# Own banks for the weight foldings, an earlier clearing, powers in batches and tables set by hand

**Trace summary.** The page is one execution under the profiler, slowest core; times in us unless marked ns, Lnnn a source line. Parts: engine busy times, 40 slices in busy tenths (PEclk is TensorE's granted clock), DMA queues, the critical chain, the costliest instruction groups (busy, mean ns, idle before and its releaser), DMA issues. The chain is left out here.

```text
span 1361.9 us, 25636 instructions
## 1 busy us (share of the span) xinstructions
PE 1048.3 (77%) x6866; PEld 823.3 (60%) x6867; DVE 800.3 (59%) x3572; ACT 662.4 (49%) x1855; POOL 899.4 (66%) x937
## 2 busy tenths in 40 slices
PE   5589999999999999998465577767777875288850
PEld 3267777777777777776354455556666664276630
DVE  1577777777777777764567233336787866133422
ACT  2167677777777777776010233226556663122210
POOL 0399889899998998993366133403667777567870
PEclk9799999999999999999555799979999998599985
DMA  3200000000000000000895222211333211289979
GB/s 119 75 17 16 16 16 16 15 15 15 15 15 15 15 8 8 0 2 1 246 300 170 80 82 80 67 57 49 98 95 90 69 24 27 70 201 236 233 139 371
DMA packets 90583, 108.43 MB, mean 80 GB/s; under 512 B 25680, under 2 KB 76424, under 8 KB 90396
## 3 DMA queue, kind: packets, MB, share of 16 engines
q1 hardware_dynamic: 58956, 82.23, 19.2%
q0 software_dynamic: 31568, 25.51, 9.5%
HBM read 59.21 MB, written 57.58 MB: 86 GB/s over the span
## 5 line engine op out<-in xcount | busy, mean ns | idle before, releaser
L476 ACT ACTIVATE pr<-sm,nmax 125x125 f32<-125x125 f32 (+1 forms) x512 | 224.7, 444 | 3.9 <-DVE nmax L620 3.8
L716 POOL TENSOR_TENSOR pr<-pr,rinv 125x250 f32<-125x250 f32 (+1 forms) x256 | 203.3, 816 | 16.7 <-DVE rinv L627 16.7
L704 POOL TENSOR_TENSOR rot<-rot,cst 128x500 f32<-128x500 f32 x128 | 150.7, 1177 | 71.0 <-DVE rot L638 69.5
L1732 POOL DMA_INDIRECT xe<-c_xr,c_rowi x128 | 156.6, 1223 | 44.5 <-issue 43.2
L620 DVE CUSTOM_DVE_ANT_0 sm<-Sp,cst 125x125 f32<-125x125 f32 (+1 forms) x512 | 150.0, 349 | 46.5 <-issue 46.5
L483 ACT COPY prT<-PT 125x750 f32<-125x750 f32 x128 | 100.8, 787 | 128.7 <-PE PT L344 128.7
L344 PEld LDWEIGHTS PT<-cst,pr 125*125 125x125 f32 x768 | 93.3, 188 | 52.3 <-issue 50.8
L344 PE MATMUL PT<-cst,pr 125*125 125x125 f32 x768 | 116.6, 288 | 9.9 <-POOL pr L716 9.6
L335 PE MATMUL Sp<-kT,qT 64*125 64x125 f32 (+1 forms) x1024 | 117.0, 347 | 0.2 <-DVE nmax L620 0.2
L373 PE MATMUL Pj<-wo,oT 128*125 128x256 f32 x768 | 102.8, 283 | 1.4 <-DVE oT L605 1.4
L373 PEld LDWEIGHTS Pj<-wo,oT 128*125 128x125 f32 x768 | 99.0, 188 | 5.7 <-DVE oT L605 1.6
(11 more groups left out here) (268 smaller groups left out, 2515.6 us busy)
## 6 DMA issues: line engine op xcount, KB each, us to landing
xe<-b_zero SPq DMA_DIRECT2D x16, 530.0 KB, 9.3
d_x<-xe SPq DMA_DIRECT2D x32, 265.0 KB, 4.3
d_wgu<-in_L_ffn_w_gate_up_dram SPq DMA_DIRECT2D x32, 256.0 KB, 3.9
xin<-in_x_dram SPq DMA_DIRECT2D x16, 500.0 KB, 3.5
b_xg<-xs SPq DMA_DIRECT2D x39, 128.5 KB, 2.1
acc<-b_zero SPq DMA_DIRECT2D x9, 512.0 KB, 11.1
b_w<-in_L_ffn_W_dram SPq DMA_DIRECT2D x16, 256.0 KB, 6.4
d_wdn<-in_L_ffn_w_down_dram SPq DMA_DIRECT2D x32, 128.0 KB, 4.5
```

Of the source, the lines that this page charges most:

```text
L476: e = act.activation(pr[:, t % 2, hd, c], sm[:, t % 2, hd, c], ACT.Exp, bias=nmax[:, t % 2, it, hd:hd + 1], scale=-1.0, accum_out=sums[:, ...
L704: pool.tensor_tensor(turned, turned, cst[:, C_SIN:C_SIN + N].unsqueeze(1).broadcast_to([128, 2, N]), ALU.mult).then_inc(rot_set, 1)
L716: e = pool.tensor_tensor(part, part, rinv[:, t % 2, :, it:it + 1].broadcast_to([HT, 2, HT * (it + 1)]), ALU.mult)
L1732: pool.indirect_dma_start(xe[:, :], bass.IndirectOffsetOnAxis(ap=rowi[:, par, it, c:c + 1], axis=0), xr[:, par, it, :], None, bounds_check ...
```

**Old kernel.**

| what | value |
|---|---|
| time before, median | 1360.7 us |
| the profiled execution: its time, its span | 1363.73 us, 1361.9 us |
| PE, PEld busy | 1048.3, 823.3 us |
| DVE, ACT, POOL busy | 800.3, 662.4, 899.4 us |
| PE clock granted, mean | 0.901 |
| DMA bytes | 108.43 MB |

**Task.**

```
h = alpha * (dct(x)[:, :64] @ W + b)                      # 16 x 250 x 256
h = h + attn0(norm(h))        # 16 heads of 64, rope, causal softmax
n = norm(h); e = argmax(n @ Wg + bg)                      # 8 experts
h = h + gelu(n @ W1[e] + b1[e]) @ W2[e] + b2[e]
n = norm(h)                   # attention1: one head, decay instead of softmax
w = exp(log(sigmoid(n @ Wd + bd)) * distance) * later
h = h + ((n Wq)(n Wk)^T / 16 * w) (n Wv) Wo * out_scale
n = norm(h); p = top4(softmax(n @ gate_w^T)), renormalised  # 32 experts, 256 places each
h = h + sum_k p_k * (silu(x Wg_e) * (x Wu_e)) Wd_e + shared expert (silu) of n
```

**Patch.**

- Prologue: the foldings get four banks of their own (those of `PT`, `O` and `Pj`, which are free until the first batch) and semaphores of their own, and stand earlier in the order of work.
- The clearing of `xe`, `acc` and the end of `out`, and three small loads for the gate, are issued by SyncE during attention0, from a zeroed part of `wraw`.
- Routing: the powers of the norms are worked out for 1, 3, 4, 4 and 4 batches at once instead of one each, with the statistics up to 6 batches ahead; its loops are unrolled.
- Experts of layer 0: a tile's destination is worked out two tiles ahead.
- Attention1: the logits come before the product `pG` on TensorE; ScalarE takes Exp and Ln from one table, loads the Silu table right after the weights and the other right after the Silu, and the Exp of the gates comes last. Each stage loads its first table by hand.

```diff
-PROLOGUE = [("basis", 0), ("freq", 0), ("tok", 0), ("zz", 0), ("freq", 1), ("tok", 1), ("zz", 1),
-            ("fold", 0), ("fold", 1), ("q", 0), ("fold", 2), ("k", 0), ("q", 1), ("v", 0), ("k", 1), ("fold", 3),
-            ("v", 1), ("fold", 4), ("q", 2), ("fold", 5), ("k", 2), ("q", 3), ("v", 2), ("k", 3), ("v", 3)]
+PROLOGUE = [("basis", 0), ("freq", 0), ("tok", 0), ("fold", 0), ("fold", 1), ("zz", 0), ("freq", 1), ("fold", 2),
+            ("tok", 1), ("q", 0), ("k", 0), ("fold", 3), ("zz", 1), ("q", 1), ("v", 0), ("k", 1), ("fold", 4),
+            ("v", 1), ("fold", 5), ("q", 2), ("k", 2), ("q", 3), ("v", 2), ("k", 3), ("v", 3)]
+FILLED_FIRST = [u for u in PROLOGUE if u[0] != "fold"]
...
+        fold_banks = [PT[:, 0, :], PT[:, 1, :], O[:, :], P[:, :]]
...
+        zeros = wraw[:, 0:2, :].rearrange("p a n -> p (a n)")
...
+            def clear_xe(n):
+                sp.dma_start(xe[bass.ds(n * (128 * ZROWS), 128 * ZROWS), :].rearrange("(p a) d -> p (a d)", a=ZROWS),
+                             zeros[:, 0:ZROWS * ROW]).then_inc(g.cleared, 16)
+
+            def clear_acc(n):
+                sp.dma_start(acc[bass.ds(n * 512, 512), :].rearrange("(p a) d -> p (a d)", a=4),
+                             zeros[:, 0:4 * D]).then_inc(g.cleared, 16)
+
             body(Step(0, 0))
+            sp.dma_start(g.wgate[:, :, :], w["L0_ffn_Wg"].rearrange("(c p) e -> p c e", p=128)).then_inc(g.gate_in, 16)
+            sp.dma_start(g.tcst[:, :], w["tile_consts"]).then_inc(g.gate_in, 16)
+            sp.dma_start(g.bgate[:, :], w["L0_ffn_bg"].rearrange("(a e) -> a e", a=1).broadcast_to([HT, E0])).then_inc(g.gate_in, 16)
             body(Step(0, 1))
+            sp.wait_ge(zeros_set, 1)
             with sp.Fori(1, B // 2 - 2) as i:
                 body(Step(i, 0))
+                clear_xe(3 * i - 3)
+                clear_xe(3 * i - 2)
                 body(Step(i, 1))
+                clear_xe(3 * i - 1)
+                clear_acc(i - 1)
             body(Step(B // 2 - 2, 0))
+            done = B // 2 - 3
+            for n in range(3 * done, FILLS):
+                clear_xe(n)
+            for n in range(done, ACCROWS // 512):
+                clear_acc(n)
+            for t in range(CAP1 // 128):
+                sp.dma_start(out[OUTROWS - 128 * (t + 1):OUTROWS - 128 * t, :], zeros[:, 0:D]).then_inc(g.cleared, 16)
+            sp.wait_ge(g.cleared, 16 * (FILLS + ACCROWS // 512 + CAP1 // 128))
...
-                g, done = fill(s, name)
                 n = name[1]
+                g, done = fold_banks[n % 4], fold_full
+                wait_for(pe, fold_done, n - 3)
                 pe.wait_ge(w_in[n % SLOTS], 16 * (n // SLOTS) + 16)
                 for c in range(DC):
-                    mm = pe.matmul(g[:, :], basis[:, c, :], wraw[:, n % SLOTS, CHUNK * c:CHUNK * c + CHUNK],
+                    mm = pe.matmul(g, basis[:, c, :], wraw[:, n % SLOTS, CHUNK * c:CHUNK * c + CHUNK],
...
+            for u in PROLOGUE:
+                if u[0] == "basis":
+                    basis_turned(st, u)
+                elif u[0] == "freq":
+                    freq_product(st, u, u[1])
+                elif u[0] == "tok":
+                    tok_product(st, u, ("freq", u[1]))
+                elif u[0] == "zz":
+                    spread_rstd(st, u, u[1])
+                elif u[0] == "fold":
+                    if u[1] == 0:
+                        after(st, ("basis", 0))
                     fold(st, u)
                 else:
-                    after(st, ("fold", FOLDS.index((u[0], u[1] // 2))))
+                    if u == ("q", 0):
+                        after(st, ("zz", 0))
+                    pe.wait_ge(fold_done, FOLDS.index((u[0], u[1] // 2)) + 1)
                     unit(st, u, 0)
+            pe.wait_ge(fold_done, len(FOLDS))
...
+            act.preload_act_table_set("exp_and_others")
...
+                        if t == 3:
+                            dve.wait_ge(w_split, 2)
+                            dve.memset(zeros[:, 0:ZROWS * ROW], 0.0).then_inc(zeros_set, 1)
...
+        POWERS = [(0, 1), (1, 4), (4, 8), (8, 12), (12, 16)]
+        AHEAD = 6
...
-            sp.wait_ge(zeroed, 2)
-            for n in range(FILLS):
-                rows = 128 * ZROWS
-                sp.dma_start(xe[bass.ds(n * rows, rows), :].rearrange("(p a) d -> p (a d)", a=ZROWS),
-                             zero[:, :]).then_inc(cleared, 16)
-            for n in range(ACCROWS // 512):
-                sp.dma_start(acc[512 * n:512 * n + 512, :].rearrange("(p a) d -> p (a d)", a=4),
-                             zero[:, 0:4 * D]).then_inc(cleared, 16)
-            for t in range(CAP1 // 128):
-                sp.dma_start(out[OUTROWS - 128 * (t + 1):OUTROWS - 128 * t, :], zero[:, 0:D]).then_inc(cleared, 16)
...
-            statistics(0)
-            norm(0, 0, None)
-            statistics(1)
-            for b in range(SLOTS):
-                norm(b + 1, (b + 1) % SLOTS, 1 if b == SLOTS - 1 else None)
+            for b in range(POWERS[1][1]):
+                statistics(b)
+            norm(0)
+            for b in range(POWERS[1][1], AHEAD):
+                statistics(b)
+            for b in range(B):
+                if b + 1 < B:
+                    norm(b + 1)
                 choose(b)
-                statistics(b + 2)
-                place(b, b)
-            with dve.Fori(1, B // SLOTS - 1) as i:
-                for q in range(SLOTS):
-                    b = SLOTS * i + q
-                    norm(b + 1, (q + 1) % SLOTS, i + (q == SLOTS - 1))
-                    choose(b)
-                    statistics(b + 2)
-                    place(b, q)
-            for q in range(SLOTS):
-                b = B - SLOTS + q
-                if q < SLOTS - 1:
-                    norm(b + 1, q + 1, B // SLOTS - 1)
-                choose(b)
-                if b + 2 < B:
-                    statistics(b + 2)
-                place(b, q)
-
+                if b + AHEAD < B:
+                    statistics(b + AHEAD)
+                place(b, b % SLOTS)
...
-            def power(b):
-                pool.wait_ge(ln_eps, b + 1)
-                pool.tensor_tensor(rstd[:, :], rstd[:, :], g.mhalf[:, :], ALU.pow).then_inc(ln_pow, 1)
+            def power(m):
+                at = slice(2 * POWERS[m][0], 2 * POWERS[m][1])
+                pool.wait_ge(ln_eps, m + 1)
+                pool.tensor_tensor(rstd[:, at], rstd[:, at], g.mhalf[:, 0:1].broadcast_to([HT, at.stop - at.start]),
+                                   ALU.pow).then_inc(ln_pow, 1)
...
+            for b in range(B):
+                if b in (2, 6, 10):
+                    power((b + 2) // 4 + 1)
+                scatter(b, b % SLOTS)
...
+            destination(0, 0, 0)
+            destination(1, 1, 0)
...
+                    if not (isinstance(s, int) and s + 2 >= TILES0):
+                        destination(s + 2, (n + 2) % ROUND, (ROUND // RING) * i + (n + 2) // RING)
+                    bias2(s, n % RING, (ROUND // RING) * i + n // RING, n % 2, expert(s))
...
-                    wait_for(pe, sh_added, k - 1)
-                    for half in range(DC):
-                        for c in range(DC):
-                            mm = pe.matmul(pG[:, N * half:N * half + N], wqk[:, c, 128 * half:128 * half + 128],
-                                           xT[:, c, :], start=(c == 0), stop=(c == DC - 1))
-                    mm.then_inc(g_full, 1)
                 if s.past:
                     pe.wait_ge(t4_out, k)
                     pe.wait_ge(run_set, k)
@@ -1493,6 +1514,14 @@
                             mm = pe.matmul(psm[0:HT, E * it:E * it + E], xTr[:, c, HT * it:HT * it + HT], gT[:, c, :],
                                            start=(c == 0), stop=(c == DC - 1))
                     mm.then_inc(l_full, 1)
+                if s.next:
+                    wait_for(pe, sh_added, k - 1)
+                    for half in range(DC):
+                        for c in range(DC):
+                            mm = pe.matmul(pG[:, N * half:N * half + N], wqk[:, c, 128 * half:128 * half + 128],
+                                           xT[:, c, :], start=(c == 0), stop=(c == DC - 1))
+                    mm.then_inc(g_full, 1)
+                if s.past:
...
+            act.preload_act_table_set("natural_log_exp_and_others")
...
+                    act.preload_act_table_set("silu_and_others")
+                    act.wait_ge(sgu_full, k)
+                    wait_for(act, sa_set, k - 1)
+                    act.activation(gs[:, :], pgu[:, 0:N], ACT.Silu).then_inc(sgs_set, 1)
+                    act.preload_act_table_set("natural_log_exp_and_others")
+                if s.soon:
+                    act.wait_ge(t3_full, k + 3)
+                    act.copy(xT[:, :, :], halves(pT)).then_inc(t3_out, 1)
+                if s.past:
                     act.wait_ge(nmax_set, k)
                     for it in range(2):
```

(145 more changed lines are left out.)

24 lines of the change are left out of this document (6 added, 18 removed).

**Estimate beforehand.** The prediction took ScalarE's table loads, then GpSimd's work, to bound attention1's step, and scattered-row waits to hold routing. Terms 21 + 7 + 25 + 8 + 3 made 64 us, taken as 61: 1300 us, range 1278 to 1322.

**Effect.** Faster: a run takes 5.8% less time than it did.

The changed kernel takes 1282.85 us (median of 4, 1274.26 to 1289.35) against 1360.88 us (1360.55 to 1364.36) before: a ratio of 0.9417, interval 0.9358 to 0.9477, 78 us less. The profiled execution is the shortest of the four, 1274.26 us, with a span of 1272.4 us, so the gains by stage that two traces give add up to 89.5 us and not to 78.

A forecast was written before the change was run, and what follows sets the result against it.

The forecast's parts named there:

- about 3 us: Stage starts and experts of layer 0: preloaded tables and the earlier destination together give about 3 us.
- Prologue (8 us): Prologue: foldings 0 and 1 fit into PE's idle time during the norms, later ones stop sharing two banks; 8 us.
- Routing (25 us = 16.7 clearing + 6.1 loads at the start + 2 powers): Routing: clearing and gate loads move under attention0, most powers leave GpSimd; 16.7, 6.1 and about 2 us, counted as 25.
- the second term: Start of routing: VectorE's 6.1 us wait for the gate's loads goes, as they move under attention0.
- Attention1 (28 us = 14 full steps at 1.5, and 7 from the thin steps): Attention1: two table loads fewer bring the Silu 2.2 to 2.6 us earlier; full steps save 21 us, thin ones about 7.
- the term of the full steps: Attention1 loop: the step falls from 15.46 to about 14.0 us; 14 full steps save 1.5 us each, 21 us.
- The bound that I had put in their place: Attention1 loop: GpSimd's eight scatters and power, 13.95 us per step with hardly a gap, hold the step at about 14.0 us.
- The way to the other side: Attention0 and attention1: 25 clearing transfers delay input loads, GpSimd and reordered matmuls eat attention1's gain; 1372 us, slower 0.03.

**Why the prediction was right in its direction and its range, and low in size.**

The forecast was 1300 us, range 1278 to 1322, as a sum of 28 us from attention1, 25 from routing, 8 from the prologue and 3 from all else. The time is 1282.85 us. The cause that brought most, the earlier destination in the experts of layer 0, is worth 27 us and had been left almost out of the sum. The prologue gave 11 us more than forecast, and routing and attention1 together 12 us less than forecast. That the time lies in the range is in part luck, as these errors cancel in part.

- **Experts of layer 0 ("about 3 us" together with the preloaded tables): the step that failed.** This stage went from 123.8 to 96.7 us. With only the destination of a tile put back to its old place, it took 124.1 us and the kernel 1309.67 us. So the place of two small VectorE instructions per tile is worth 27 us, the largest single cause. They free a row buffer, and the load for a later tile waits for that in SyncE. As long as they stood behind the previous tile's result, a loop of result, destination, load and products closed every two tiles, as the waits in the code show: behind the first tiles TensorE waited 17.3 us for such loads before, 15.0 us with the old place put back, and not once in the changed kernel. Two tiles ahead, it is TensorE that sets the pace: it was busy for 89.86 of 115 us before (762 to 877 us), and for 82.59 of 87 after (725 to 812 us). I had put the change down as small without looking at what the load waited for. The preloaded tables gave nothing that these traces show: with the destination put back the stage was as long as before, and the last stage took 179.3 us here, but 181.7 to 185.0 in six other traces with the same code, against 183.6 before.
- **Prologue (8 us): right mechanism, too small.** It gained 19.1 us. The order, the part that I priced from the matmuls of two foldings, is worth 5 to 8 us: with the old order and own banks the first scores of attention0 came at 61.7 us, against 73.0 before and 53.2 to 57.0 with the new order. The other 11 us came with the old order too, about 9 of them from the start of the foldings on. Those go with the own banks: before, the last three foldings stood 7 us apart, and two of them waited 2.96 us each for VectorE to empty the one before. Beside the waits, the clock played its part, which I had not counted: the three foldings took 10.6 us before, at a granted clock of 0.50, and 6.2 us with own banks and the old order. I had named the banks and given them nearly nothing.
- **Routing (25 us = 16.7 clearing + 6.1 loads at the start + 2 powers): nearly right.** It gained 19.7 us. With the clearing alone put back, routing took 106.9 us instead of 91.3, so that term measured 15.6. From the end of attention0 to the first statistics it now takes 2.0 us instead of 8.4, which is the second term. The two make 22.0 us, so something else in the stage costs about 2. The powers gave nothing where they were tried, with the clearing in place: statistics to last row number took 90.5 us, against 88.8 with one power per batch. A power for 8 columns takes 1.67 us where one for 2 takes 0.72, so the five batched ones still cost 7.2 us, against 11.6 for sixteen.
- **Attention1 (28 us = 14 full steps at 1.5, and 7 from the thin steps): the tables were the right cause, the term of the full steps was twice too large.** The stage gained 21.1 us. The three thin steps at the start gave 8.8 us. The twelve after them average 14.6 us, against 15.5 before, and gave 10 us in place of 21. With TensorE's old order put back, and only the edits on ScalarE left, the 15 steps from the first to the last weighted sum took 203.4 us, against 226.5 us before: ScalarE's tables and order did it. The bound that I had put in their place, 13.95 us of GpSimd's work per step, is not what the step follows. Seven of the twelve full steps took less, down to 13.1 us, and GpSimd still waited 11.5 us for VectorE from 893 to 1033 us. The three longest, of 17.0 to 18.1 us, have two parts that I had left out. VectorE must wait until the scattered rows have landed before it reuses their buffer, and TensorE idles for 2.9 to 4.2 us before it can turn the batch; and TensorE is granted 1.2 instead of 2.4 GHz around or after that wait. With half of the scatters left out, every full step took 12.9 to 13.1 us at full clock, so it is the scatters that bring on both. That TensorE waits and then runs slower is what the Trainium skill describes in "TensorE: Matmul & The Clock Gate", section "HAM oscillation — how this bites in real kernels": a wait that comes back in every turn of a loop lets the clock drop each time. The trace agrees in part: with ScalarE's old order put back the clock was at 0.50 in a part of every step, while in the changed kernel it fell in four of the full steps and stayed at 1.00 in the last seven, in spite of waits of up to 3.71 us.
- **TensorE's new order in attention1 was taken as harmless, and it gained nothing.** With only that order put back, the kernel took 1275.25 us and the 15 steps 203.4 us, against 207.4 to 214.7 with it. With ScalarE's old tables and order put back and TensorE's new order kept, the steps took 17.1 us, against 15.3 before the change, and the kernel 1322.62 us.
- **The way to the other side, clearing transfers that hold back the input loads, hardly came.** Attention0 took 576.4 to 579.4 us with them and 575.6 without.

About the size of the whole: the traces give 89.5 us and the medians 78. The executions of the changed kernel lie 15 us apart, those of before 4, and the traced one is the shortest. In four traces with the same code in attention1 the 15 steps took 207.4, 210.9, 210.9 and 214.7 us, and the granted clock stood at 0.50 for 20, 31, 31 and 34 us of them. With half of the scatters left out it never fell there, and the four executions lie 0.4 us apart. So the slow-clock steps probably spread the times; but the other kernels with this attention1 spread by 3 to 4 us only, and what decides it in an execution stays open.

**What to carry to other kernels.**

A few cheap instructions that free a buffer can hold a whole loop, when a load waits for them and they stand behind the result of the tile before: follow what the load's queue waits for, and count how many tiles the loop of waits spans. When a wait is taken off the path, the next bound must be priced with everything behind it (the landing of its transfers, the clock after the idle time) and not by the busy time of its engine. When several edits go in together, try each alone: here one of them, TensorE's order in attention1, gained nothing.

**What the runs showed of the hardware that was not expected.**

The wait that goes ahead of a lower clock need not be long, and its length alone does not decide. In the changed kernel TensorE was busy at a granted clock of 1.00 up to 912 us, waited 2.87 us, and was then granted 0.50 from 917 to 921 us; the eight matmuls of `pG` took 3.68 us there against 1.94. Later it waited 3.71 us, and the clock stayed at 1.00. In the kernel before, the waits for the Silu were 2.3 to 2.6 us in each step, and from 985 us on the clock fell behind every second one. Here are a line of the timeline and a window of the changed kernel (in a window: its us, then busy us and instructions of PE, PEld, DVE, ACT and POOL, the granted clock, DMA share and GB/s):

```profile
976.63 0.65 PE L1480 MATMUL c_pT<-cst,c_xr 125*128 125x125 f32 x4 [3.71 <-DVE c_xr L1650]
```

```profile
973.00:981.00 8.00, 4.37 (x27) 4.00 (x28) 5.79 (x24) 1.31 (x3) 6.54 (x8) 1.00 0.23 49
```

And of the kernel before:

```profile
1016.25 1.64 PE L1530 MATMUL c_pG<-c_swd,c_a 128*125 128x256 f32 x4 [2.53 <-DVE c_a L1710]
...
1031.49 1.13 PE L1530 MATMUL c_pG<-c_swd,c_a 128*125 128x256 f32 x4 [2.41 <-DVE c_a L1710]
```

```profile
1016.00:1020.00 4.00, 3.75 (x10) 2.79 (x10) 3.83 (x18) 0.21 (x1) 1.85 (x3) 0.59 0.21 60
1031.00:1035.00 4.00, 2.47 (x10) 1.71 (x10) 3.81 (x17) 0.45 (x1) 2.21 (x3) 1.00 0.28 68
```

There the drop cost nothing: from 985 us on the steps with it took 15.2 to 15.3 us and those without 15.3 to 15.5.

A switch of ScalarE's table cost 1.28 us and hardly more. The timeline of the kernel with ScalarE's old order:

```profile
987.43 0.20 ACT L1602 ACTIVATE c_dec<-c_dec 125x2 f32<-125x2 f32 x1
987.65 1.28 ACT L1603 ACT_TABLE_LOAD   x1
...
988.94 0.79 ACT L1608 ACTIVATE c_wgt<-dcst,c_dec 125x125 f32<-125x125 f32 x2
```

From the end of the Ln at 987.63 to the start of the Exp there are 1.31 us. Each of the 36 loads of the changed kernel took 1.283 us. The Trainium skill, "ScalarE: Activation LUTs", section "What ACT_TABLE_LOAD costs", gives about 1283 ns for the load, which the trace confirms, and a drain of about 1380 ns on top, which does not show here; the measurement decides, and a switch is priced at 1.3 us.
